# Softmax row sums by TensorE with a matrix of ones, inverted in place, in an attention and expert kernel

## The edit

The accumulator of the exponential is not read. After the value matmuls PE runs the same 32 matmuls again, with a constant matrix (zeros, 16 columns of ones, zeros) in the place of the values, into the other half of the output bank. The sums then stand where the normalisation needs them, 16 times over. DVE inverts 128 x 256 of them out of PSUM, and multiplies. The inversion moves from after the exponentials to after the matmuls, and one multiplication moves a unit later. The buffers of row sums and of widened sums are gone.

```diff
+        ones_w = sb("ones_w", [P, 3 * HD], F32, early)
+        l_inv = sb("l_inv", [P, SEQ], F32, early)
@@ values (TensorE)
-                for kb, pT in ((0, pT0), (1, pT1)):
-                    for odd in range(2):
-                        for g in (2 * pp, 2 * pp + 1):
-                            for r in (odd, 2 + odd):
-                                at, col = 64 * (g % 2) + 32 * (r // 2), HD * (1 - odd)
-                                last = pe.matmul(O_BANK[at:at + 32, P * kb:SEQ], v_sb[par][:, kb, g, col:col + 32],
-                                                 pT[g][:, r, :], start=(kb == 0 and odd == 0),
-                                                 stop=(kb == 1 and odd == 1), skip_group_check=True)
-                last.then_inc(pv_done, 2)
-                pe.wait_ge(l_wide_ready, 2 * b + pp + 1)
-                for qb in range(2):
-                    last = pe.transpose(O_BANK[:, SEQ + P * qb:SEQ + P * qb + P], l_wide[:, qb, :], ident)
-                last.then_inc(l_turned, 1)
+                if isinstance(b, int) and b == 0 and pp == 0:
+                    pe.wait_ge(set_up, ONES_SET)
+
+                def over_keys(to, weights):
+                    for kb, pT in ((0, pT0), (1, pT1)):
+                        for odd in range(2):
+                            for g in (2 * pp, 2 * pp + 1):
+                                for r in (odd, 2 + odd):
+                                    at, col = 64 * (g % 2) + 32 * (r // 2), HD * (1 - odd)
+                                    last = pe.matmul(O_BANK[at:at + 32, to + P * kb:to + SEQ],
+                                                     weights(kb, g)[:, col:col + 32], pT[g][:, r, :],
+                                                     start=(kb == 0 and odd == 0), stop=(kb == 1 and odd == 1),
+                                                     skip_group_check=True)
+                    return last
+
+                over_keys(0, lambda kb, g: v_sb[par][:, kb, g, :])
+                over_keys(SEQ, lambda kb, g: ones_w).then_inc(pv_done, 2)
@@ exps (ScalarE)
                     act.activation(probs[g % 2][qb][:, 2 * pair + r, :], s_neg[u][:, r, 0:n], ACT.Exp,
-                                   bias=m_neg[:, u, r:r + 1], scale=-1.0,
-                                   accum_out=row_sum[b_par][:, g // 2, qb, head:head + 1]).then_inc(probs_ready, 1)
+                                   bias=m_neg[:, u, r:r + 1], scale=-1.0).then_inc(probs_ready, 1)
@@ invert and norm (VectorE)
-            def invert(b, par, pp):
+            def invert(b, pp):
 
                 n = 2 * b + pp
-                dve.wait_ge(probs_ready, 32 * b + 16 * pp + 16)
-                need(dve, l_wide_ready, n)
-                dve.reciprocal(l_inv[:], row_sum[par][:, pp].rearrange("p q h -> p (q h)")).then_inc(l_step, 1)
-                dve.wait_ge(l_step, 2 * n + 1)
-                need(dve, l_turned, n)
-                dve.tensor_copy(l_wide[:].rearrange("p q (h d) -> p (q h) d", d=HD),
-                                l_inv[:].unsqueeze(2).to_broadcast([P, 4 * REP, HD])).then_inc(l_wide_ready, 1)
+                dve.wait_ge(pv_done, 2 * n + 2)
+                need(dve, normed, n)
+                dve.reciprocal(l_inv[:], O_BANK[:, SEQ:2 * SEQ]).then_inc(l_inverted, 1)
 
             def norm(b, par, pp):
 
                 n = 2 * b + pp
-                dve.wait_ge(l_turned, n + 1)
                 if pp == 0:
                     need(dve, wo_done, b - 1)
-                need(dve, normed, n)
-                dve.tensor_copy(l_rows[:], O_BANK[:, SEQ:2 * SEQ]).then_inc(l_step, 1)
-                dve.wait_ge(l_step, 2 * n + 2)
-                dve.tensor_tensor(attn_T[par][:, pp, :], O_BANK[:, 0:SEQ], l_rows[:], ALU.mult).then_inc(normed, 1)
+                dve.wait_ge(l_inverted, n + 1)
+                dve.tensor_tensor(attn_T[par][:, pp, :], O_BANK[:, 0:SEQ], l_inv[:], ALU.mult).then_inc(normed, 1)
@@ the order of VectorE in a batch
                         if (g, u) == (1, 0):
                             if one_behind:
-                                norm(b - 1, o, 1)
+                                invert(b - 1, 1)
                             if two_ahead:
                                 split_k(b + 2)
+                            if one_behind:
+                                norm(b - 1, o, 1)
-                        if (g, u) == (1, 3):
-                            invert(b, par, 0)
                         if (g, u) == (3, 0):
+                            invert(b, 0)
+                        if (g, u) == (3, 1):
                             norm(b, par, 0)
-                        if (g, u) == (3, 3):
-                            invert(b, par, 1)
@@ behind the loop
+            invert(b, 1)
             norm(b, 1, 1)
```

More of the change, by code:

```diff
@@ L60 @@
 PACKS_BLANK = V_BLANK + 4
+ONES_SET = PACKS_BLANK + 2
 BIG = 3.0e38
@@ L275, in build @@
         qk_packed = [sem(f"qk_packed{i}") for i in range(2)]
-        l_turned, l_step = sem("l_turned"), sem("l_step")
+        l_inverted = sem("l_inverted")
         scores_ready, biased, probs_ready = sem("scores_ready"), sem("biased"), sem("probs_ready")
         pt_ready, pt_copied, pv_done = sem("pt_ready"), sem("pt_copied"), sem("pv_done")
-        l_wide_ready, normed, wo_done = sem("l_wide_ready"), sem("normed"), sem("wo_done")
+        normed, wo_done = sem("normed"), sem("wo_done")
         ln_step, ln_root, x1_ready = sem("ln_step"), sem("ln_root"), sem("x1_ready")
@@ L819, in copy_v, with exps @@
                                ).then_inc(v_copied, 1)
-            def exps(b, b_par, g, u):
+            def exps(b, g, u):
                 pair, qb = u // 2, u % 2
@@ L828, in exps @@
                 for r in range(2):
-                    head = REP * (g % 2) + 2 * pair + r
                     act.wait_ge(biased, 2 * unit + r + 1)
                     act.activation(probs[g % 2][qb][:, 2 * pair + r, :], s_neg[u][:, r, 0:n], ACT.Exp,
-                                   bias=m_neg[:, u, r:r + 1], scale=-1.0,
-                                   accum_out=row_sum[b_par][:, g // 2, qb, head:head + 1]).then_inc(probs_ready, 1)
+                                   bias=m_neg[:, u, r:r + 1], scale=-1.0).then_inc(probs_ready, 1)
             def copy_pt(b, g, j):
@@ L871, in body @@
                         if g < GROUPS - 1:
-                            exps(b, par, g + 1, u)
+                            exps(b, g + 1, u)
                         elif ahead:
-                            exps(b + 1, o, 0, u)
+                            exps(b + 1, 0, u)
                         if (g, u) == (0, 2) and two_ahead:
@@ L892, in _ @@
             for u in range(4):
-                exps(0, 0, 0, u)
+                exps(0, 0, u)
             attention_loop(act, body)
@@ L981, in _ @@
                 dve.memset(k_pack[i][0:P // 2, :, 1, :].bitcast(F32), 0.0).then_inc(set_up, 1)
+            dve.memset(ones_w[:], 0.0).then_inc(set_up, 1)
+            dve.wait_ge(set_up, PACKS_BLANK + 1)
+            dve.memset(ones_w[:, HD:2 * HD], 1.0).then_inc(set_up, 1)
             dve.memset(ones_b[:], 1.0).then_inc(set_up, 1)
```

## The computation

```python
scores = einsum('bqgrd,bkgd->bgrqk', q, k) * scale + bias
attn = softmax(scores, axis=-1)
o = einsum('bgrqk,bkgd->bqgrd', attn, v).reshape(B, S, Hd)
x = layernorm(x + o @ Wo.T)
x = layernorm(x + ffn(x))          # routed and shared experts
```

## Where the time went without the edit

| | |
|---|---|
| time, median of 3 | 540.93 us (540.43 to 545.69) |
| span of the profiled execution | 542.1 us |
| busy over the span: PE, DVE, ACT, POOL | 461.4, 367.9, 321.2, 226.5 us |
| mean granted clock of TensorE | 0.957 |
| L831 accumulator reads, ACT | 256, 49.2 us in all |
| L1034 widening, DVE, 80 to 200 us | 9, mean 368 ns |
| L1044 copy of the turned rows, DVE, 80 to 200 us | 9, mean 420 ns |

### Profiler output for the unedited kernel

The page is one execution under the profiler, slowest core; times in us unless marked ns, Lnnn a source line. Parts: engine busy times, 40 slices in busy tenths (PEclk is TensorE's granted clock), DMA queues, the critical chain, the costliest instruction groups (busy, mean ns, idle before and its releaser), DMA issues.

```text
span 542.1 us, 12959 instructions
## 1 busy us (share of the span) xinstructions
PE 461.4 (85%) x3218; PEld 381.6 (70%) x3219; DVE 367.9 (68%) x1711; ACT 321.2 (59%) x1087; POOL 226.5 (42%) x244
## 2 busy tenths in 40 slices
PE   4378778787968787888879999999999999999993
PEld 2355667575757565554448899999999999998772
DVE  4035586979697969987445577777777777771674
ACT  1058998888888878933104456565655555553024
POOL 0000000071717262667743457666666666664000
PEclk9657999999999879999998999999999999999999
DMA  4669649777787843999968655555555555522994
GB/s 131 142 222 271 159 114 209 145 203 167 221 179 216 182 144 112 259 279 414 413 223 271 220 158 171 151 160 164 155 152 164 161 162 167 143 71 79 422 415 171
DMA packets 68715, 107.92 MB, mean 199 GB/s; under 512 B 9269, under 2 KB 55098, under 8 KB 67520
## 3 DMA queue, kind: packets, MB, share of 16 engines
q1 hardware_dynamic: 53472, 74.62, 48.5%
q0 software_dynamic: 10752, 26.13, 15.2%
q10 hardware_dynamic: 4448, 6.65, 3.6%
HBM read 64.03 MB, written 43.33 MB: 198 GB/s over the span
## 4 chain that ended last, share of the span: by engine, by line
PE 49%; DVE 13%; DMA 13%; POOL 8%; ACT 8%; issue 6%; SPq 2%; POOLq 0%; ACTq 0%; DVEq 0%
PE bank L726 21%; PE bank L735 11%; POOL routed L1440 8%; DMA expert_w<-expert_out 6%; ACT probs L831 5%; DVE s_neg L1015 5%; PE bank L716 5%; PE bank L500 3%; PE bank L563 2%; DMA xg_all<-routed 2%; ACT pT L842 2%; DMA k_scratch<-k_lo 1%; PE bank L519 1%; DMA k_pack<-k_scratch 1%; DMA routed<-rows,position 1%
## 5 line engine op out<-in xcount | busy, mean ns | idle before, releaser
L1440 POOL DMA_INDIRECT routed<-rows,position x96 | 93.3, 972 | 182.9 <-DVE position L1179 154.5
L1450 POOL DMA_INDIRECT expert_out<-rows,out_row x128 | 130.5, 1020 | 85.6 <-issue 59.9
L831 ACT ACTIVATE probs<-s_neg,m_neg 128x128 f32<-128x128 f32 (+1 forms) x256 | 114.0, 449 | 33.6 <-DVE m_neg L1015 33.1
L1015 DVE CUSTOM_DVE_ANT_0 s_neg<-bank,bias_sb 128x128 f32<-128x128 f32 (+1 forms) x256 | 79.7, 352 | 49.0 <-PE bank L532 47.7
L929 ACT ACTIVATE eg<-bank 128x128 f32<-128x128 f32 x128 | 35.6, 278 | 84.6 <-PE bank L726 81.3
L735 PE MATMUL bank<-expert_w,ea 128*128 x256 | 78.4, 388 | 2.2 <-DVE ea L1336 0.7
L726 PEld LDWEIGHTS bank<-x1T,xn 128*128 128x128 f32 x512 | 67.9, 195 | 3.9 <-issue 0.4
L532 PE MATMUL bank<-k_pack,q_pack 128*128 128x256 f32 (+1 forms) x128 | 58.4, 465 | 13.6 <-DMA k_pack<-k_scratch 11.2
L726 PE MATMUL bank<-x1T,xn 128*128 128x128 f32 x512 | 68.8, 278 | 0.0
L936 ACT ACTIVATE rows<-bank,pick 128x256 f32<-128x256 f32 x128 | 60.1, 469 | 2.6 <-DVE out_row L1349 2.2
L842 ACT ACTIVATE pT<-bank 128x512 f32<-128x512 f32 x96 | 55.7, 582 | 0.0
(11 more groups left out here) (162 smaller groups left out, 796.8 us busy)
## 6 DMA issues: line engine op xcount, KB each, us to landing
xg_all<-routed SPq DMA_DIRECT2D x128, 137.5 KB, 2.2
expert_w<-expert_out SPq DMA_DIRECT2D x16, 768.0 KB, 12.3
expert_w<-expert_weights SPq DMA_DIRECT2D x9, 1024.0 KB, 24.0
q_pack<-q_scratch SPq DMA_DIRECT2D x32, 256.0 KB, 4.7
routed<-empty SPq DMA_DIRECT2D x8, 550.0 KB
k_pack<-k_scratch SPq DMA_DIRECT2D x16, 256.0 KB, 7.0
expert_w<-expert_weights ACTq DMA_DIRECT2D x8, 384.0 KB, 5.3
xt<-xT SPq DMA_DIRECT2D x9, 256.0 KB, 3.4
```

Of the source, the lines that this page charges most:

```text
L831: act.activation(probs[g % 2][qb][:, 2 * pair + r, :], s_neg[u][:, r, 0:n], ACT.Exp, bias=m_neg[:, u, r:r + 1], scale=-1.0, accum_out=row_ ...
L1015: dve.tensor_tensor_reduce(out=s_neg[u][:, r, 0:n], in0=SCORES[u][:, n * r:n * r + n], in1=bias_sb[:, REP * g + 2 * pair + r, SEQ - n:SEQ] ...
L1440: pool.indirect_dma_start(routed, bass.IndirectOffsetOnAxis(ap=position[b % ROW_BUFS][:, t, j:j + 1], axis=0), rows[b % ROW_BUFS][:, t, :] ...
L1450: pool.indirect_dma_start(expert_out, bass.IndirectOffsetOnAxis(ap=out_row[:, k:k + 1], axis=0), ey[k], None, bounds_check=TOKENS * TOPK - ...
```

## Forecast, written ahead of the run

A ring of waits through PE and DVE, no engine full, was taken to set the period: about +2.2 us a batch over seven periods, +15 us, less 3 us from ACT, end covered, gives 553 us, 8 in 10 between 541 and 562.

## Measured

New time over old: 1.049, so slower.

| | before | after |
|---|---|---|
| time, median of 4 | 543.20 us (540.43 to 545.69) | 567.78 us (566.10 to 571.42) |
| ratio, 95% interval | | 1.049 (1.044 to 1.054) |
| span of the profiled execution | 542.1 us | 564.3 us |
| busy PE, DVE, ACT | 461.4, 367.9, 321.2 us | 484.3, 379.3, 300.4 us |

The kernel became 24.6 us slower by the medians, and 22.2 us by the two profiled spans. ACT does 20.8 us less work over the span, PE 22.9 us and DVE 11.4 us more.

What follows compares the result with a forecast made beforehand.

Steps and rivals of the forecast that it cites:

- 15 us for the periods: Attention loop: about +2.2 us a batch over seven periods, +15 us.
- A ring of waits sets the period, and DVE carries most of it: Mid-attention batch of 25.92 us: PE gapless 83.93 to 90.15, DVE to 108.4, ACT and turns close in under 1.5 us.
- The length of the inversion: DVE reciprocal growing from 16 to 256 columns: 6.4 ns a column, estimated at 1.78 us.
- One of two sets of matmuls is paid: PE: second 32 matmuls cost 1.44 us, replace 0.37 of turns; +1.07 us in the gapless stretch, other set in idle time.
- 2.2 us a batch at full clock: One attention batch: DVE's +1.4 us and PE's +1.07 us, together about +2.2 us.
- The DVE term: DVE: longer inversion replaces old reciprocal, widening, copy and gaps; +0.65 to +0.8 us, two a batch, +1.4 us.
- ACT is relieved of 6.1 us a batch, and batches that it leads give 3 us back: ACT loses 32 reads, 6.1 us a batch, 0.2 to 0.4 on the ring; batches it carries more return about 3 us.
- The clock of TensorE: PE's granted clock: the prediction gave it no term in the sum.
- The last inversion is hidden behind the loop: Behind the loop: the last inversion adds under 3 us, covered by a chain of routed scatters on POOL.
- The other side: ACT's relief removes DVE's wait on scores, returning 1.5 us a batch beyond additions: 530 us; faster by over 1%, chance 0.13.

## Afterwards

### Why the prediction was right in direction and too small

The main cause of the slowdown is the inversion of 128x256 sums on DVE, 1.75 us at 16 places. With only 16 of its 256 columns inverted and everything else of the change in place, the kernel took 536.3 us instead of 567.8, a little faster than the kernel before (ratio 0.991, 0.987 to 0.994). An inversion of that size added alone to the kernel before made it 6.0% slower (574.3 us against 540.8).

By the two profiled spans the kernel became 22.2 us slower. Seven periods at full clock make 14.2 us of this, the loop grew by 5.8 us beyond them, the loop's first split of the keys came 1.5 us earlier, and behind the loop 1.9 us were added up to the last scatter and 1.8 us after it (14.2 + 5.8 - 1.5 + 1.9 + 1.8). The forecast had 15 us for the periods, took 3 us off for ACT, and put clock and end at nothing: 12 us.

**A ring of waits sets the period, and DVE carries most of it: right, but for its end.** The prediction read from the chain of waits that PE's gapless stretch and DVE's long one set the 25.9 us of a batch, although no engine was full. DVE had 4.4 us idle there (21.56 busy of 25.92), yet 28.0 us of inversions added alone to the kernel before made it 33.5 us slower: the idle time lay where DVE waits for scores, not where the inversions stand. The prediction also let DVE carry the chain to 108.4 us and ACT close it in under 1.5 us. There the step was wrong. ACT worked without a gap from 103.56 us to the exponential that the turns at 109.19 us need, so the last 5.7 us of the ring were ACT's.

**The length of the inversion: right.** It was worked out as 1.78 us from 247 ns for 16 columns and 553 ns for 64; it took 1.753 us. The Trainium skill, VectorE: DVE Perf Modes, "First, the fixed hardware budget", says that the pipe of VectorE runs a reciprocal as an iterative division in hardware, with a repeat count of 8. Taken as eight cycles a column at the page's 0.96 GHz, this would be an estimate of 8.3 ns. The rows have 6.2 ns a column ((1,753 - 254) / 240), so the trace does not bear that estimate out, and the measured figure decides.

**One of two sets of matmuls is paid: right.** The prediction took 1.07 us a batch for it, net of the turns. The PE stretch of the ring grew by 1.12 us. With these matmuls alone added to the kernel before, it took 551.0 us against 540.8, and a full-clock batch grew by 1.28 us.

**2.2 us a batch at full clock: right in the sum, with a part misplaced.** It was 2.03 us. The DVE term set the removed work (old inversion, widening, copy of the turned rows) against the new inversion one for one, twice: +1.4 us. Up to the first maximum in the last group, where DVE carries the ring, this held for the first inversion: +0.65 us. The second inversion and the missing reads together made +0.27 us, on the stretch that ACT carries. There the old copy, inversion and widening had cost the ring nothing by this reading, and the new inversion cost only the 0.93 us for which ACT waited behind it, less 0.66 us of reads. The place of this inversion counts by itself: with it moved behind the last unit, at the same work, the kernel took 556.1 us instead of 567.8, and a full-clock batch 26.96 us instead of 27.95.

**ACT is relieved of 6.1 us a batch, and batches that it leads give 3 us back: the step that failed first.** ACT's busy time fell by 2.8 us a batch (22.65 to 19.87), since exponentials without reads between them overlap. Of the 3 us at most 1.5 us show: the loop's first split of the keys began at 41.88 us instead of 43.42. Taking the reads away alone made the kernel before 535.0 instead of 541.9 us, and 0.45 us a batch at full clock where the prediction had counted 0.2 to 0.4 us, so the reads were worth something by themselves. In the changed kernel ACT waited longer for DVE's maxima: 24.0 us in all in three batches against 10.5. First the kernel before, 83.93 to 162.87 us, and then the one after, 95.43 to 183.61 us:

```profile
ACT probs L831 <- DVE m_neg L1015: 10.5, 21, 0.9
```

```profile
ACT probs L833 <- DVE m_neg L1019: 24.0, 29, 2.1
```

The time freed on ACT became waiting for DVE.

**The clock of TensorE was left out of the sum: the second step.** Seven periods of 2.03 us make 14.2 us, and the profiled loop grew by 20.0 us. (From its first split of the keys at 43.42 us to the sixth time that DVE works out the positions of the experts' rows, at 232.12 us, it took 188.7 us; after, from 41.88 to 250.62, 208.7 us.) The longest batches are those of lower clock:

```profile
152.92:183.61 30.69, 25.98 (x238) 19.96 (x236) 23.05 (x114) 19.87 (x51) 11.86 (x14) 0.89 0.66 168
```

PE, DVE and ACT have the same work there as in the batch of 27.95 us at clock 1.00, and it is 2.7 us longer. At half clock (1.2 instead of 2.4 GHz) the query projection, 8 matmuls on the ring, took 2.83 us instead of 1.73:

```profile
142.24 2.83 PE bank L499 x8
```

Between 40 and 265 us the trace's clock record has 20.5 us at half clock before the change and 30.7 us after it. In most of the traces it moves with what the engines do. Where inversions leave PE waiting it is long: 48.4 us with the inversion added alone, 44.4 us with the inversions but no matmuls with ones. Where PE has little idle time it is short: 6.8 us with 16 columns inverted, 6.8 us with the matmuls added alone. The kernel before without its reads does not fit: 27.3 us, with PE's work unchanged. The Trainium skill, TensorE: Matmul & The Clock Gate, "What's actually happening", says that a gate sets this clock by how busy the engine has been recently; the first four of these traces agree, and the one without the reads does not.

How much of the 24.6 us the clock alone made was not isolated; the difference of 20.0 and 14.2 us, about 5.8 us, is an upper reading of it. An estimate can be made from the price of half clock. The batch of 30.69 us has 6.8 us of it and is 2.7 us longer. Of seven runs of the kernel before, five with a mean clock of 0.964 or 0.965 took 539.5 to 541.7 us, and two with 0.949 or 0.950 took 545.0 and 545.2 us: some 16 us more at half clock (0.0145 of 540 us, twice, as half the clock is granted), 4.4 us more time. So the 10.2 us more of it after the change are worth 3 to 4 us.

**The last inversion is hidden behind the loop: half right.** From the sixth working out of the positions to the last it took 25.6 us before (232.12 to 257.70) and 28.5 us after (250.62 to 279.13), 2.9 us more. The last scatter began at 278.6 us before and at 299.0 us after, 20.4 us later, while the sixth set came 18.5 us later: 1.9 of the 2.9 us came through. The scatters on POOL had been taken as a full cover. In the kernel before, POOL waited for no positions any more once the sixth set was there; after the change it had to wait for the seventh:

```profile
268.95 0.98 POOL L1438 DMA_INDIRECT routed<-rows,position  x1 [2.67 <-DVE position L1176]
```

**The other side, a faster kernel by ACT's relief: it did not come about, but is not empty.** The prediction priced it at 530 us. With 16 of the 256 columns inverted the change does come out 0.9% under the kernel before, with the matmuls with the ones paid for.

What stays open: the single parts do not add up. Added alone to the kernel before, matmuls and inversions make +10.2 and +33.5 us, and the reads alone -6.9 us. These are 36.8 us; the change as a whole made 24.6, so if the parts added up, all removals of DVE and PE work together (widening, copies, short inversions, turns) would have given 12.2 us, though 16 times 0.25, 0.37 and 0.42 us of DVE alone are 16.6 us. That half of this work stood where ACT carries the ring fits this, but no run took these removals alone, and the 33.5 us hold a lower clock than the changed kernel had.

### What to carry to other kernels

Price an operation on the free size that it will have, and by two sizes in the trace: sums copied 16 times over made the inversion seven times as long (247 ns to 1,753 ns), which outweighed 49.2 us of accumulator reads taken from ACT, the busiest engine of a batch. Before counting an engine's idle time as room, look at where on the ring it lies: DVE's 4.4 us a batch were no room for the inversions, and the same inversion moved behind the maxima that ACT waits for was 11.6 us cheaper. A chain of waits names one engine at a time, so look in the list of each engine's instructions whether another one had no gap there: ACT had none in the last 5.7 us of the ring, which the chain put down to DVE. When work makes TensorE wait, or leaves it less to do, add the price of its lower clock: with the inversion added alone the stage ran 48.4 us at 1.2 GHz instead of 20.5, and the changed kernel without its matmuls with the ones 44.4 us instead of 30.7.

### What was not expected of the hardware

More matmuls cost less than their time where they fill gaps: 512 more of them, 16 sets of 1.3 to 1.4 us, made the kernel before 10.2 us slower. In the trace with them the attention stage ran 6.8 us at half clock instead of 20.5, and every batch between 60 and 167 us was at full clock. And a cost on DVE came back larger than it was: 28.0 us of added inversions made 33.5 us, with the half clock growing from 20.5 to 48.4 us.
